# Chunked delta-rule attention: the products of keys and queries with the decay from the chunk's beginning, on GpSimd instead of VectorE

### What does this kernel compute?

```
s = s * alpha[..., None]                        # alpha: one decay per key channel
u = einsum('bhd,bhdv->bhv', k, s)
s = s - beta * outer(k, u) + beta * outer(k, v)
out = einsum('bhdv,bhd->bhv', s, q)
```

### Which lines change?

`kq_start[:, p]` is multiplied by GpSimd in a new function `start_products`, called ahead of each wait for the next differences. It waits for the keys and queries of the pair and for its factors, and for the first pair for the reads of the last chunk. Those who relied on VectorE's `kend_ready` as a sign that `kq_start` is written, or that `kq` and `mem` are read, now also wait for `start_ready`: ScalarE ahead of new keys and new drives, TensorE ahead of `predict`, GpSimd ahead of clearing `tu`, and the two engines' parts of the head.

```diff
+        def start_products(c, p):
+            g3 = mem[:, p, :, :].rearrange("p b t -> p (b t)")
+            pool.wait_ge(kq_ready.sem, kq_ready.at(c, 2 * p + 2))
+            pool.wait_ge(e_ready.sem, e_ready.at(c, p + 1))
+            if p == 0 and later(c):
+                pool.wait_ge(by.full.sem, by.filled(c, f"y{TILES - 1}", 1))
+            settle(c)
+            pool.tensor_tensor(kq_start[:, p, :, :], kq[:, p % 2, :, :], g3.unsqueeze(1).broadcast_to([P, 2, TOK]),
+                               ALU.mult).then_inc(start_ready.sem, 1)
...
         def body(c, nxt, last):
             if nxt:
                 load_x(nxt)
-            for p in range(2, HP):
-                pool.wait_ge(kend_ready.sem, kend_ready.at(c, p - 1))
-                settle(c)
-                differences(c, p)
+            for p in range(HP):
+                start_products(c, p)
+                if p + 2 < HP:
+                    pool.wait_ge(kend_ready.sem, kend_ready.at(c, p + 1))
+                    settle(c)
+                    differences(c, p + 2)
 
             pool.wait_ge(kend_ready.sem, kend_ready.at(c, HP))
+            pool.wait_ge(start_ready.sem, start_ready.at(c, HP))
             settle(c)
             pool.memset(tu, 0.0).then_inc(tu_cleared.sem, 1)
...
@@ VectorE, cross_products
             if p == 0 and later(c):
-
-                dve.wait_ge(by.full.sem, by.filled(c, f"y{TILES - 1}", 1))
-            g3 = mem[:, p, :, :].rearrange("p b t -> p (b t)")
-            dve.tensor_tensor(kq_start[:, p, :, :], kq[:, s, :, :], both(g3), ALU.mult)
-            if p == 0 and later(c):
                 for j in range(2):
                     dve.wait_ge(bd[j].drained.sem, bd[j].emptied(c, f"d{TILES - 1}", 1))
```

More of the change, by code:

```diff
@@ L576, in attention @@
     cross_step = sig("cross_step", 2 * HP)
+    start_ready = sig("start_ready", HP)
     bsel_cleared, bsel_step = sem("bsel_cleared"), sem("bsel_step")
@@ L854, in drives @@
                 act.wait_ge(kend_ready.sem, kend_ready.at(f, HP, 1))
+                act.wait_ge(start_ready.sem, start_ready.at(f, HP, 1))
             for p in range(HP):
@@ L881, in keys @@
                 act.wait_ge(kend_ready.sem, kend_ready.at(c, p - 1))
+                act.wait_ge(start_ready.sem, start_ready.at(c, p - 1))
             if p == 0 and later(c):
@@ L982, in body @@
                 act.wait_ge(kend_ready.sem, kend_ready.at(c, HP))
+                act.wait_ge(start_ready.sem, start_ready.at(c, HP))
                 head_on_scalar(act, last, room, "tu")
@@ L1195, in predict @@
                 pe.wait_ge(kend_ready.sem, kend_ready.at(c, HP))
+                pe.wait_ge(start_ready.sem, start_ready.at(c, HP))
             if later(c):
@@ L1654, in solve @@
                 dve.wait_ge(kend_ready.sem, kend_ready.at(c, HP))
+                dve.wait_ge(start_ready.sem, start_ready.at(c, HP))
                 b = bank_of[f"kend{HP - 1}"]
```

### What did one profiled run look like?

One profiled execution on the slowest core, in us unless ns is written; L12 is line 12 of the kernel. 1 busy time (PEld: TensorE's weight loads), 2 busy tenths in 40 slices (PEclk: granted clock), 3 DMA queues, 4 the chain that ended last, 5 costly groups with the idle time before them and its releaser, 6 DMA issues. The chain is left out here.

```text
span 1799.2 us, 47324 instructions
## 1 busy us (share of the span) xinstructions
PE 1444.8 (80%) x18540; PEld 957.8 (53%) x18568; DVE 1269.3 (71%) x3341; ACT 634.5 (35%) x1342; POOL 352.3 (20%) x515
## 2 busy tenths in 40 slices
PE   2587989697978988797879888898879898975785
PEld 0352765365635654475536653575437663662675
DVE  5578578966887768866897688775886678444564
ACT  4330354123521353134422352135413442222574
POOL 1210131014200330014101420024101410110232
PEclk8568997899689977998889978998889869886898
DMA  8991001000010001000100001000100010003223
GB/s 253 328 270 29 8 8 32 12 14 20 9 24 22 5 20 31 19 8 20 32 0 22 23 8 24 22 5 20 31 18 14 13 26 13 13 20 105 74 77 129
DMA packets 128140, 81.99 MB, mean 46 GB/s; under 512 B 75185, under 2 KB 118513, under 8 KB 127922
## 3 DMA queue, kind: packets, MB, share of 16 engines
q1 hardware_dynamic: 124466, 69.94, 14.1%
q0 software_dynamic: 3456, 8.95, 1.5%
HBM read 27.72 MB, written 51.15 MB: 44 GB/s over the span
## 5 line engine op out<-in xcount | busy, mean ns | idle before, releaser
L792 POOL COPY kx<-kend_t 32x256 f32<-32x256 f32 x256 | 104.3, 407 | 782.1 <-PE ps L1369 763.6
L1304 PE MATMUL ps<-wv,ident 128*128 128x512 f32 x320 | 173.4, 675 | 10.6 <-DVEq L1683 10.6
L1760 DVE SCALAR_TENSOR_TENSOR state<-state,gam,ps 128x128 f32<-128x128 f32 x512 | 137.4, 341 | 44.7 <-PE ps L1369 39.8
L1702 DVE TENSOR_TENSOR nv<-ps,nrm 128x512 f32<-128x512 f32 x64 | 44.3, 692 | 137.6 <-PE ps L1221 137.4
L1369 PE MATMUL ps<-w,kx 128*64 128x128 f32 x2048 | 127.4, 278 | 0.0
L1672 DVE TENSOR_TENSOR nv<-kq,kq_blk 128x31 f32<-128x31 f32 (+15 forms) x248 | 115.6, 466 | 7.4 <-DVE kq L1665 1.4
L1304 PEld LDWEIGHTS ps<-wv,ident 128*128 128x128 f32 x320 | 67.6, 221 | 97.8 <-issue 81.0
L1369 PEld LDWEIGHTS ps<-w,kx 128*64 128x64 f32 x2048 | 111.9, 138 | 12.9 <-issue 12.9
L1547 DVE TENSOR_TENSOR kq_leaf<-kq,eleaf 128x1024 f32<-128x1024 f32 x32 | 41.9, 1310 | 92.2 <-ACT kq L888 92.0
L235 PE MATMUL ps<-eleaf,wf 128*128 128x512 f32 x112 | 66.3, 722 | 46.6 <-DVEq L1683 27.5
L1008 ACT ACTIVATE w<-ps 128x512 f32<-128x512 f32 x64 | 38.2, 597 | 172.2 <-PE ps L1325 172.2
(11 more groups left out here) (313 smaller groups left out, 3321.8 us busy)
## 6 DMA issues: line engine op xcount, KB each, us to landing
slot_d<-row SPq DMA_DIRECT2D x16, 2064.0 KB, 20.5
xin<-slot_d SPq DMA_DIRECT2D x39, 129.0 KB, 2.1
a_d<-yt SPq DMA_DIRECT2D x8, 512.0 KB, 2.6
kq_blk<-a_d SPq DMA_DIRECT2D x32, 128.0 KB, 2.8
u_d<-kq SPq DMA_DIRECT2D x8, 512.0 KB, 2.6
ub<-u_d SPq DMA_DIRECT2D x128, 32.0 KB, 1.9
wall<-in_w SPq DMA_DIRECT2D x8, 512.0 KB, 8.0
xt<-in_xT POOLq DMA_DIRECT2D x8, 256.0 KB, 3.4
```

The source lines that it names most:

```text
L792: m = pool.tensor_copy(kx[part, :, b4, :], kend_t[part, g, 2 * q:2 * q + 2, :])
L1304: pe.matmul(bw.t[:, :], ident[:, :], wv[:, 0:512], start=True, stop=True)
L1760: k = dve.scalar_tensor_tensor(out=state[:, hp, b, :], in0=state[:, hp, b, :], scalar=gam[:, hp, b:b + 1], in1=bd[j].t[:, DV * x:DV * x + ...
```

### How fast was the old version?

| what | value |
|---|---|
| time, median of 3 | 1800.77 us |
| span of the profiled execution | 1799.2 us |
| busy: TensorE / VectorE / ScalarE / GpSimd | 80% / 71% / 35% / 20% |
| `kq_start` on VectorE (L1565), 128x1024 f32 | 32 times, median 1218 ns |
| differences on GpSimd (L734), 128x512 f32 | 128 times, medians 1036 to 1098 ns |
| one chunk: leaf product of pair 0 / 1 / 2 / 3 starts | 840.95 / 854.32 / 863.40 / 877.34 us |
| the same chunk: keys and queries of pair 3 written by ScalarE | 873.05 us |
| the same chunk: `km` of pair 0 written / leaf matmuls of pair 0 start | 842.78 / 845.48 us |
| the same chunk: last row product, store, first step of the solve | 891.54, 892.13, 900.14 us |

### What happened to the run time?

Slower: a run takes 1.2% more time than it did.

The changed kernel took 1821.16 us (median of four, 1819.4 to 1827.75), the kernel before beside it 1801.83 us: 1.0115 times as long, 95% interval 1.0083 to 1.0146. It is slower by some 20 us. TensorE's granted clock does not account for this: in an execution of each kernel with the same mean granted clock, 0.858 of 2.4 GHz, the span was 1799.2 us before and 1820.5 us after.

What follows compares the result with a forecast made beforehand. VectorE was taken to bound each of the 8 chunk fronts from pair 2 on. Per chunk -2.3 (relief), +2.4 (pair 2) and +1.5 (pair 3) gave +1.6 us, times 8 +13: 1814 us, 8 in 10 between 1797 and 1826.

Steps and rivals of the forecast that it cites:

- VectorE and GpSimd take turns where both have instructions with two SBUF inputs: Front of each chunk: overlapping two-input instructions lengthen, as the leaf product took 2.02 us in place of 1.22.
- The other way that the forecast named: GpSimd's products fall mostly beside VectorE's PSUM or one-input operations, blocking nothing: -18 us, 1782 us; faster had chance 0.13.
- GpSimd's product takes 2.1 us: The moved product of 1024 elements on GpSimd, estimated at 2.1 us from its 1.04 us for 512.
- VectorE is relieved of 2 x 1.13 us a chunk on its path: Products of pairs 2 and 3 leave VectorE's path in the front: -2.3 us a chunk, -18 us if only this counts.
- The standing for pairs 0 and 1 fits into the room there: VectorE's up to 2.1 us of standing fits: TensorE takes pair 0's operands 2.7 us late; VectorE idles 6.12 before pair 1.
- a push of pair 1 by about 1 us: Pair 1 ends about 1 us later, moving pair 3's differences into pair 2's leaf products: +2 to +3 us standing there.
- Pair 2 costs 1.3 us a chunk net, pair 3 0.4 us: Net of VectorE's relief; standing alone was +2.4 us a chunk at pair 2, +1.5 at pair 3's convolution.

### Why was the prediction right on the direction and low on the size?

The forecast was 1814 us against 1800.77, +13 us; measured were +19 us, 1.0115 times, at 1821.16 us. The main cause of the outcome is contention between VectorE and GpSimd: each product of keys and queries on GpSimd makes VectorE stand for 2.2 us, and takes only 1.22 us of work from it. VectorE's busy time shows it, 1269.3 us before and 1301.4 after with 32 products fewer, and two runs isolate it: with a GpSimd product of the same size added to the kernel before, on constants and awaited by no other engine, the kernel took 1836.59 us against 1790.1; with memsets of about the same length in the product's place and all the change's waits it took 1776.38 us.

Point by point:

- *VectorE and GpSimd take turns where both have instructions with two SBUF inputs.* Right, and it was readable before the change: GpSimd's last difference and VectorE's leaf product took 2.02 us each in place of 1.04 and 1.22, and the next VectorE product 1.52 in place of 0.68. After the change `km` took 2.85 us in place of 0.68 beside the product. The other way that the forecast named, that GpSimd's products fall mostly beside instructions that block nothing, is out: over 32 products VectorE stood for 71 us. The page "SBUF — State Buffer" of the Trainium skill, section "Who interferes with whom", states this as a rule: a VectorE instruction with two SBUF inputs contends with a GpSimd instruction that reads SBUF, and not with one that only writes. The traces agree in both halves: 2.2 us of standing for each product, and `km` at 0.68 us beside a memset.
- *GpSimd's product takes 2.1 us, twice its 1.04 us for 512 elements.* Right within a tenth: 2.2 us from the end of VectorE's leaf product to its own, and 2.35 us in its shortest records. The profile's mean of 3.03 us includes its standing.
- *VectorE is relieved of 2 x 1.13 us a chunk on its path, 18 us in all.* Right within the interval: with GpSimd's product cut to 8 elements, or replaced by memsets, the kernel took 0.9909 and 0.9908 times the kernel before, 16 us of 1790 (10 to 22). Both leave zeros in `kq_start`, which may be part of it; the fronts alone were 11 and 17 us shorter in one execution each. Taking pairs 0 and 1 off VectorE brought nothing, as was said: from the leaf product of pair 0 to that of pair 2, the kernel with memsets took 23.2 us a chunk and the kernel before 22.6.
- *The standing for pairs 0 and 1 fits into the room there.* This is the step that failed. With these two pairs alone on GpSimd the kernel was 1.0048 times as long (1.0022 to 1.0073), about 8.6 us. The forecast did carry a push of pair 1 by about 1 us, but put all of its price on pair 2. The room, from the end of `km` to the first leaf matmul on it, was read from one chunk, where it was 2.7 us, and no chunk has more. In the eight chunks of that timeline it was 2.13, 1.20, 2.69, 1.43, 2.70, 1.07, 1.59 and 2.07 us, less than the 2.2 us of standing in six. In the chunk of the forecast TensorE's granted clock was at 0.56 of 2.4 GHz between the first two leaf products. In chunk 1 it was 0.71, TensorE was done earlier with its squares, and the room was 1.2 us. The two windows (columns: window, length, busy time and instruction count of TensorE, its weight loads, VectorE, ScalarE and GpSimd, granted clock, share and GB/s of the DMA engines), and then the timeline of chunk 1 before and after:

```profile
840.95:854.32 13.37, 11.41 (x156) 8.53 (x156) 7.22 (x9) 7.05 (x16) 4.12 (x4) 0.56 0.01 1
251.57:263.38 11.81, 9.71 (x156) 6.48 (x156) 7.22 (x10) 7.19 (x17) 4.11 (x4) 0.71 0.01 2
```

```profile
251.57 1.22 DVE L1547 TENSOR_TENSOR kq_leaf<-kq,eleaf 128x1024 f32<-128x1024 f32 x1 [0.21 <-ACT kq L888]
252.72 0.68 DVE L1548 TENSOR_TENSOR km<-kq,dleaf 128x512 f32<-128x512 f32 x1
...
254.60 1.73 PE L1158 MATMUL ps<-kq_leaf,km 64*32 64x64 f32 x64
...
263.38 1.23 DVE L1547 TENSOR_TENSOR kq_leaf<-kq,eleaf 128x1024 f32<-128x1024 f32 x1 [4.55 <-ACT kq L888]
```

```profile
256.51 1.22 DVE L1566 TENSOR_TENSOR kq_leaf<-kq,eleaf 128x1024 f32<-128x1024 f32 x1 [0.21 <-ACT kq L905]
257.65 2.85 DVE L1567 TENSOR_TENSOR km<-kq,dleaf 128x512 f32<-128x512 f32 x1
...
260.65 2.23 PE L1176 MATMUL ps<-kq_leaf,km 64*32 64x64 f32 x64 [1.04 <-DVE km L1567]
...
270.03 1.23 DVE L1566 TENSOR_TENSOR kq_leaf<-kq,eleaf 128x1024 f32<-128x1024 f32 x1 [5.24 <-ACT kq L905]
```

  Before, `km` was there at 253.40 and the leaf matmuls began at 254.60. After, TensorE had stood 1.04 us when `km` came at 260.50, and the leaf product of pair 1 began 13.52 us behind that of pair 0 in place of 11.81. Not all of these 1.7 us are standing: the granted clock of the stretch was 0.64 after, and with pair 2 alone on GpSimd, where nothing stands at pair 0, the same stretch took 13.23 us at 0.61. So stretches at a like clock are to be compared. Over chunks 1 to 7 of all eight kernels' timelines, the stretch from pair 0 to pair 1 took 12.7 us on average without a product of GpSimd beside pair 0 and 13.4 with one at 0.60 to 0.65, 11.5 and 12.4 at 0.69 to 0.74, and 13.9 with and without at 0.50 to 0.52. Standing at pair 0 costs some 0.7 to 0.9 us a chunk, and nothing where the clock is lowest.

  With pairs 0 and 1 alone on GpSimd, TensorE's leaf matmuls waited for `km` of pair 0 in five of the eight chunks, 0.8 to 1.2 us each. The view of that line (in its last row: releaser, us in total, times; weight loads are counted too):

```profile
L1177 PE MATMUL ps<-kq_leaf,km x2048: 216/310/313, 81.6 to 1473.6; 64*32 64x64 f32 x187
...
  DVE km L1568: 8.1, 7
```

  In the kernel with all four products on GpSimd such waits are new too, 5.7 us. The waits for the mask `ab` grew from 3.7 to 15.7 us, but all of them except one of 0.9 us lie at pair 3, behind the mask of pair 2, and belong to the standing of pairs 2 and 3. The same view of the kernel before and then of the one after:

```profile
L1158 PE MATMUL ps<-kq_leaf,km x2048: 216/311/314, 81.6 to 1470.6; 64*32 64x64 f32 x187
...
  DVE ab L1578: 3.7, 3
```

```profile
L1176 PE MATMUL ps<-kq_leaf,km x2048: 216/311/313, 80.6 to 1493.2; 64*32 64x64 f32 x187
...
  DVE ab L1592: 15.7, 8
...
  DVE km L1567: 5.7, 5
```

- *Pair 2 costs 1.3 us a chunk net, pair 3 0.4 us.* Alone on GpSimd, and so without the push from the pairs ahead of it, pair 2 came to 1.0036 times the kernel before, 6.4 us or 0.8 a chunk; its interval of 2 to 11 us holds the forecast's 10. Pair 3 was set too low: it came to 1.0068, 12 us or 1.5 a chunk, with an interval of 6 to 18 us against the forecast's 3. The convolution stood for 2.0 to 2.2 us (4.30 to 4.51 in place of 2.33) in five of its seven runs in the changed kernel, where 1.5 was set down. That is about 4 us of the 9 that are missing; where the rest comes from is not shown.

The range of 1797 to 1826 us held the time because its upper end allowed for more standing than the sum had. The sum itself was short by 6 to 8 us. Alone, pairs 0 and 1 cost 8.6 us more than it had for them and pair 3 some 9 us more, pair 2 some 4 us less. These do not add up exactly, 27 us for the parts against 20 for the whole, so how the shortfall divides is known only within the intervals.

### What carries over to other kernels?

Work moved from a busy VectorE to an idle GpSimd is not free if both read from SBUF at the same time: before such a move, look for pairs of lengthened records in which one engine's instruction ends where the other's own time begins, and price the move as GpSimd's duration added to VectorE's queue, less what leaves it. Here that was 2.2 us for 1.22. Work for GpSimd that only writes ran beside VectorE at no cost. A stretch in which VectorE reads PSUM (the mask kept its 0.68 us beside GpSimd's product) or waits for a DMA would be the place for the rest; that placement was not tried. And room on a path that includes TensorE is to be read in several repeats of a loop, not in one: here it was 2.7 us in the chunk that was read and 1.1 to 2.7 us over all eight, with a granted clock of 0.56 and 0.71 in the same stretch of two chunks.

### What was not expected of the hardware?

VectorE's queue of instructions with two SBUF inputs, one right behind the other, does not keep GpSimd out: at pair 0 of one chunk after the change GpSimd got its turn after a single leaf product of 1.23 us, although `km` began 0.09 us before that product's end. Nor is it always VectorE that goes first: the leaf product is recorded with up to 3.38 us in the kernel after, where GpSimd was ahead. And an instruction with one input can stand too. Once in seven times the copy of three columns per sequence (128x48, 0.15 us otherwise) took 1.86 us and ended with GpSimd's product, in the kernel after; with a product on constants added to the kernel before it took 1.88 us once. The record of the kernel after:

```profile
1294.10 1.86 DVE L1431 COPY hn<-hn 128x48 f32<-128x48 f32 x1
...
1293.53 2.39 POOL L748 TENSOR_TENSOR kq_start<-kq,mem 128x1024 f32<-128x1024 f32 x1 [3.09 <-ACT kq L905]
```

The forecast had counted copies among the operations that block nothing. In its section "Who interferes with whom" the page "SBUF — State Buffer" of the Trainium skill names copies among the operations that can contend with GpSimd, when they run in a two-port mode. The two records agree that a copy can stand; no trace here shows in which mode it ran.
